# Softmax attention on one core: the scores at the head of each slot, the transposes of P behind them, five buffers for transposed P, and the small products in other slots

## The chip, the cores and the metric

One core of a Trainium2 chip runs the whole kernel as one launch. The metric is the device time in microseconds, the median of several runs. One execution was profiled; every row below is from that execution.

## The reference

Sixteen sequences of 250 rows with 192 numbers go through four steps. First 175 of the 250 rows are kept, by a score. Then comes a linear attention with decay, then softmax attention, then a layer of 16 experts, two of them for each row. The change lies in the third step alone, which per sequence is

```python
q, k, v = split(rms_norm(x) @ w_qkv)            # 12 query heads, 3 key/value heads of 64
q, k = rope(q), rope(k)
attn = softmax(where(causal, q @ k.T / 8, min)) # per query head
h = x + (attn @ v) @ w_out
logits = rms_norm(h) @ w_router                 # what the experts' step begins with
```

## The kernel before

Each engine has its own program, written out by hand, and waits on semaphores for the others. An engine takes its instructions strictly in the order of its program, so a wait at the head of the queue holds back all that stands behind it.

The 175 kept rows of a sequence are two tiles of T = 88 rows. **A batch** is one sequence. It is worked in **six slots** s = 0 to 5 (`for s in range(NPU)`): slots 0 to 2 take the first tile of queries against 88 keys, for the key/value heads 0 to 2 ("narrow"), slots 3 to 5 the second tile against 176 keys ("wide"). A slot has two units e = 0, 1 of two query heads each. `batch(b, ...)` stands once on each engine and says what it does in each slot of batch b. Beside the attention of b it carries the projections of the next batch (`nxt`), the output product of the last one (`prev`) and the router of the one before that (`prev2`). `pair(i)` is an even batch and an odd one after it; the expert choice of four tiles (`group`) is spread over such a pair.

What a slot does, by names and lines:

- TensorE (PE): `project2` (L1487) and `project2_halves` (L1493, L1495) make queries and keys of the next batch, in slots 1 to 4; in slot 5 `values` (L1502) stands in their place. Each waits on `s_turn`, that `rope` of the slot before has read the bank `proj`. `masks` (L1519) writes the causal mask into a bank of `sc3`, and waits for the exponent of unit 0 of the slot before. `scores2` (L1532) adds the scores. `transpose_p` (L1543) transposes P of two slots ago into the one bank `spare_bank`: one part for a narrow slot, two for a wide one, so that slots 5, 0 and 1 have two. `weigh` (L1555) is P times V of three slots ago. `output2` (L1563, 12 matmuls) is the product with `w_out`, twice in a batch. `transpose_xr` (L1479), `transpose_m` (L1572), `route` (L1580) and `count` (L1588 to L1593) are small.
- VectorE (DVE): `peak` (L1155) takes the row maxima of the scores. `share` (L1162, L1166) divides P of the last slot by its sums. `rope` (L1146, L1147) turns what `project2` made in the same slot. `close2` (L1172, L1174) adds an output product to the residual rows. `rms_rows` (L1121) and `rows3` (L1186) scale rows for the next step. `router` has parts 0 to 5 (L1195 to L1236) of small instructions in a chain.
- ScalarE (ACT): `exponent` (L769), `pT_copy` (L781), `oT_copy` (L789), and copies of other products.
- GpSimd (POOL): `rotate` (L592, L593), `stream` (L599), `norm3` (L605, L606), `dispatch` (L611). SyncE (SP) places the rotated queries and keys by 36 DMAs per batch (L440, L444).

The order of the work around the change in `batch` on PE is: transposes of P (which wait on `s_pn`, set by `share`), then projection, mask and scores, then the second part of the transposes, the small products, and `weigh` last. The small products share the bank `misc`.

Of the kernel before, what the change touches and what calls it, by code (L numbers as in the profile page):

```python
# [24 lines left out]
T = (KEEP + 1) // 2  # L25
# [60 lines left out]
def build(nc, a, out):  # L86
# [6 lines left out]
    with ctx:  # L93
# [115 lines left out]
        before = right(attn, "before", [T, T])  # L209
# [4 lines left out]
        causal = right(attn, "causal", [T, T])  # L214
# [3 lines left out]
        xrT = right(attn, "xrT", [128, 2, 2, S])  # L218
        turn_c = right(attn, "turn_c", [128, 2, 2, S])
# [9 lines left out]
        pT = right(attn, "pT", [T, 4, 2 * S])  # L229
# [137 lines left out]
        PBUF = (0, 1, 2, 3, 0, 1, 2, 3, 0)  # L367
# [317 lines left out]
        def _(act):  # L685
# [72 lines left out]
            def exponent(b, s):  # L758


                w = (T, S)[s // NKV]
                if s >= 2:
                    wait_apart(act, s_tp, NPART * b + last_part(s - 2))
                elif not isinstance(b, int) or b:
                    wait_apart(act, s_tp, NPART * (b - 1) + last_part(NPU + s - 2))
                for e in range(2):
                    wait_apart(act, s_shift, NUNIT * b + 2 * s + e + 1)
                    for m in range(2):
                        ins = act.activation(pr[:, s % 2, e, m * w:(m + 1) * w], sc3[0:T, (2 * s + e) % 3, m * w:(m + 1) * w], ACT.Exp,  # L769
                                             bias=shift[:, s % 2, e, m:m + 1], accum_out=den[:, s % 2, e, m:m + 1])  # L770
                    ins.then_inc(s_pr, 1)

            def pT_copy(b, s, part=0):

                q = last_part(s) - 1 if s < NKV else last_part(s) - 2 + part
                act.wait_ge(s_tp, NPART * b + q + 1)
                if q < 4:
                    wait(act, s_pv, NPU * (b - 1) + (6, 5, 5, 6)[q])
                else:
                    act.wait_ge(s_pv, NPU * b + (0, 0, 0, 0, 1, 2, 3, 4, 4)[q])  # L780
                act.copy(pT[:, PBUF[q], :], PT2[0:T, 0:2 * S]).then_inc(s_pT, 1)  # L781
# [38 lines left out]
            def batch(b, u, prev, prev2, nxt, group, gu, turn, weights=None):  # L820

                for s in range(NPU):
                    pb, ps = earlier(b, prev, s, 2)
                    if pb is not None:
                        pT_copy(pb, ps)
# [9 lines left out]
                    if s == 1 and prev2 is not None:  # L835
                        put(prev2, u, gu, turn)
                    if s == 2 and prev2 is not None:
                        logit_copy(prev2, u, group)
                    if s == 5 and weights is not None:
                        weight_exp(weights)  # L840
                    pb, ps = earlier(b, prev, s, 3)
                    if pb is not None:
                        oT_copy(pb, ps)

            def pair(i, gu=0, turn=0, first=False, last=False):

                batch(2 * i, 0, None if first else 2 * i - 1, None if first else 2 * i - 2, 2 * i + 1, i - 1, gu, turn)
                batch(2 * i + 1, 1, 2 * i, None if first else 2 * i - 1, None if last else 2 * i + 2, i - 1, gu, turn,
                      None if first else i - 1)
# [12 lines left out]
            mT_copy(B - 2)  # L862
            pT_copy(B - 1, 5, 1)
# [68 lines left out]
        def _(dve):  # L932
# [312 lines left out]
            def batch(b, u, prev, nxt, nxt2, group=None, gu=0):  # L1245
                for s in range(NPU):
                    peak(b, s)
                    if group is not None and u == 0 and s == 3:
                        router(group, gu, 5)
# [12 lines left out]
                    if s == 5 and prev is not None:  # L1262
                        rows3(prev)
                    if group is not None and u == 1 and s >= 3:
                        router(group, gu, s - 3)
                    if group is not None and u == 0 and s in (0, 2):
                        router(group, gu, {0: 3, 2: 4}[s])

            def pair(i, gu=0, first=False, last=False):

                batch(2 * i, 0, None if first else 2 * i - 1, 2 * i + 1, None if last else 2 * i + 2,
# [5 lines left out]
                batch(2 * i + 1, 1, 2 * i, None if last else 2 * i + 2, None if last else 2 * i + 3, None if first else i - 1, gu)  # L1277
# [11 lines left out]
            share(B - 1, NPU - 1)  # L1289
            close2(B - 1, 0)  # L1290
            for part in (3, 4, 5):
                router(NPAIR - 2, 0, part)
# [72 lines left out]
        def _(pe):  # L1365
# [200 lines left out]
            def transpose_m(b):  # L1566

                pe.wait_ge(SM["m"], b + 1)
                wait(pe, SM["mT"], b)
# [30 lines left out]
            def batch(b, u, prev, prev2, nxt, group=None):  # L1600
                for s in range(NPU):
                    pb, ps = earlier(b, prev, s, 2)
# [24 lines left out]
                    if pb is not None and ps >= NKV:  # L1627
                        transpose_p(pb, ps, 1)
# [194 lines left out]
```

## Time and profile before

| | |
|---|---|
| median of 3 runs | 1128.99 us (1127.56 to 1130.09) |
| the profiled execution | 1131.07 us, its span 1128.8 us |
| PE busy in the span | 894.3 us (79%) |
| DVE, ACT, POOL busy | 542.1 (48%), 416.6 (37%), 380.8 us (34%) |
| attention, first mask to last | 294.2 to 806.6 us |
| of these 512.40 us, busy | PE 420.78, DVE 274.00, ACT 241.37, POOL 146.23 us |
| granted TensorE clock there | 0.84 of full speed |

Matmuls are pipelined, so a busy PE isn't PE at its peak. A granted clock of 1.00 is 2.4 GHz and 0.50 is 1.2 GHz; a stretch that has both shows a mean. The mask matmuls (L1519) come twice in each slot, so the time from the first of one slot to the first of the next is the length of the slot.

### The profile page before, as it was taken

To read this page: it belongs to the slowest core of one execution; us is meant where nothing else is said; L and a number is where in the kernel's file an instruction comes from. 1 tells how busy PE (TensorE), PEld (TensorE's weight loads), DVE (VectorE), ACT (ScalarE), POOL (GpSimd) and SP (SyncE) were. 2 spreads that over 40 slices of the span, in tenths; PEclk is the share of its full clock that TensorE was granted. 3 is DMA by queue.
4 is the path that set the end of the run, shared out by engine and by line. 5 is a ranking of instruction groups with operands and counts; after the bars stand their busy time and mean duration, and the time that the engine had idled before them with its cause. 6 is when DMAs were issued, how large, how long until landed. Compare 5 with 4: busy or idle time off the path is not lost. (4 is left out here: it accounts for less than half of the span.)

```text
span 1128.8 us, 22374 instructions
## 1 busy us (share of the span) xinstructions
PE 894.3 (79%) x6232; PEld 663.2 (59%) x6233; DVE 542.1 (48%) x1767; ACT 416.6 (37%) x1490; POOL 380.8 (34%) x505
## 2 busy tenths in 40 slices
PE   0049999998688877878886888887736999999994
PEld 0038878887466666666665666665523655555562
DVE  4377854565245564645656464564551332323331
ACT  3121211121244553535444353553413444444441
POOL 3146852333212221414224151332252333333333
PEclk9999989999578998979788896987867999999997
DMA  3421243000101111222112120121035323232320
GB/s 98 127 81 50 60 146 146 0 0 1 34 25 39 40 51 45 67 66 58 53 53 62 44 67 24 30 57 35 16 81 189 45 42 45 40 44 43 44 35 4
DMA packets 69328, 61.71 MB, mean 55 GB/s; under 512 B 19524, under 2 KB 64817, under 8 KB 68741
## 3 DMA queue, kind: packets, MB, share of 16 engines
q1 hardware_dynamic: 53317, 48.22, 14.8%
q0 software_dynamic: 14784, 11.86, 6.4%
q10 hardware_dynamic: 1152, 0.80, 0.2%
q8 instruction: 25, 0.41, 0.2%
q14 instruction: 50, 0.41, 0.1%
HBM read 32.13 MB, written 17.26 MB: 44 GB/s over the span
## 5 line engine op out<-in xcount | busy, mean ns | idle before, releaser
L769 ACT ACTIVATE pr<-sc,shift 88x88 f32<-88x88 f32 (+1 forms) x384 | 136.0, 363 | 86.6 <-DVE shift L1155 84.3
L1155 DVE TENSOR_REDUCE shift<-sc 88x2 f32<-88x176 f32 (+1 forms) x192 | 73.7, 423 | 186.1 <-PE sc L1532 185.5
L592 POOL TENSOR_TENSOR rot<-turn_c,turn_s 96x176 f32<-96x176 f32 (+1 forms) x64 | 35.7, 558 | 352.2 <-DVE turn_s L1147 291.9
L672 POOL DMA_INDIRECT out<-ys,stream_rows x60 | 92.8, 1547 | 178.8 <-DVE ys L1344 121.7
L1543 PE MATMUL spare_bank<-ident,pr 88*88 88x88 f32 x576 | 80.9, 269 | 59.3 <-DVE pr L1166 42.0
L1543 PEld LDWEIGHTS spare_bank<-ident,pr 88*88 88x88 f32 x576 | 51.4, 134 | 98.5 <-DVE pr L1166 64.0
L781 ACT COPY pT<-spare_bank 88x352 f32<-88x352 f32 x144 | 65.4, 454 | 113.4 <-PE o_bank L1555 59.8
L1563 PE MATMUL misc<-wout,oT 128*88 128x192 f32 x384 | 90.3, 398 | 0.3 <-ACT logit L806 0.3
L1344 DVE TENSOR_SCALAR ys<-sc,wv_ 128x192 f32<-128x192 f32 x60 | 25.1, 418 | 128.1 <-DMA out<-ys,stream_rows 127.5
L1739 PEld LDWEIGHTS sc<-wdn,hT 128*128 128x128 f32 x360 | 56.9, 189 | 42.1 <-issue 42.1
L1739 PE MATMUL sc<-wdn,hT 128*128 x360 | 74.4, 343 | 7.7 <-DVE ys L1344 6.0
L1563 PEld LDWEIGHTS misc<-wout,oT 128*88 128x88 f32 x384 | 72.9, 198 | 12.5 <-issue 4.8
L1532 PE MATMUL sc<-kT,qT 64*88 64x88 f32 (+1 forms) x768 | 73.4, 318 | 3.4 <-DMA qT<-rot 3.4
L769 ACT ACTIVATION_READ_ACCUMULATOR pr<-sc,shift 88x1 f32 x384 | 75.8, 198 | 0.0
L1166 DVE TENSOR_TENSOR pr<-pr,rden 88x352 f32<-88x352 f32 x144 | 71.0, 519 | 3.3
L611 POOL DMA_INDIRECT rows_d<-send,slot x64 | 65.5, 1023 | 17.8 <-issue 16.7
L1555 PE MATMUL o_bank<-pT,val 88*64 88x176 f32 x576 | 70.7, 357 | 0.1
L1487 PE MATMUL proj<-xrT,w 128*128 128x176 f32 (+1 forms) x256 | 59.8, 362 | 9.6 <-DVE turn_s L1147 8.8
L1532 PEld LDWEIGHTS sc<-kT,qT 64*88 64x88 f32 x768 | 60.1, 181 | 8.8 <-issue 3.8
L901 ACT COPY hT<-sc 128x384 f32<-128x384 f32 x60 | 28.8, 479 | 74.5 <-PE sc L1731 74.5
L1717 PE MATMUL proj<-wgu,xgT 128*128 x120 | 51.4, 510 | 2.8 <-issue 2.7
L1369 PE MATMUL sc<-ident,score 125*8 125x125 f32 x3 | 1.0, 386 | 65.3 <-DMA rowbase<-in_rowbase 41.1
(216 smaller groups left out, 1974.0 us busy)
## 6 DMA issues: line engine op xcount, KB each, us to landing
qT<-rot SPq DMA_DIRECT2D x384, 22.0 KB, 1.8
stream_rows<-rows_d SPq DMA_DIRECT2D x60, 98.0 KB, 1.9
wgu<-in_wgu SPq DMA_DIRECT2D x10, 576.0 KB, 4.0
wdn<-in_wdn SPq DMA_DIRECT2D x2, 2304.0 KB, 11.7
kT<-rot SPq DMA_DIRECT2D x192, 22.0 KB
wgu<-in_wgu SPq DMA_DIRECT2D x2, 1728.0 KB, 9.5
X<-in_x SPq DMA_DIRECT2D x4, 750.0 KB
all_scores<-scores_d SPq DMA_DIRECT2D x4, 488.3 KB
```

The lines of the kernel that those rows point to most:

```text
L611: pool.indirect_dma_start(out=rows_d, out_offset=bass.IndirectOffsetOnAxis(ap=slot[:, u, p, j:j + 1], axis=0), in_=send[:, u, j, :], in_of ...
L672: pool.indirect_dma_start(out=out.rearrange("b t d -> (b t) d"), out_offset=bass.IndirectOffsetOnAxis(ap=xg[:, slot, D:D + 1].bitcast(I32) ...
L769: ins = act.activation(pr[:, s % 2, e, m * w:(m + 1) * w], sc3[0:T, (2 * s + e) % 3, m * w:(m + 1) * w], ACT.Exp, bias=shift[:, s % 2, e, ...
L781: act.copy(pT[:, PBUF[q], :], PT2[0:T, 0:2 * S]).then_inc(s_pT, 1)
L1155: dve.tensor_reduce(shift[:, s % 2, e], src, AX, ALU.max, negate=True).then_inc(s_shift, 1)
L1166: dve.tensor_tensor(p[:, e], p[:, e], over(e), ALU.mult).then_inc(s_pn, 1)
L1487: pe.matmul(proj[0:w, c, 0:S], w3[:, c, lo:lo + w], xrT[:, u, c, :], start=True, stop=False, skip_group_check=True)
L1532: ins = pe.matmul(sc3[0:T, (2 * s + e) % 3, m * w:(m + 1) * w], qT[lo:lo + HD, u, g, m, j * T:(j + 1) * T], kT[lo:lo + HD, u, g, 0:w], sta ...
L1543: ins = pe.transpose(PT2[0:T, n * T:(n + 1) * T], pr[:, s % 2, e, lo:lo + T], ident[0:T, 0:T])
L1555: ins = pe.matmul(o_bank[HD * e:HD * e + HD, 0:S], val[:, u, blk, g * HD:(g + 1) * HD], src, start=blk == 0, stop=blk == j, skip_group_che ...
L1563: ins = pe.matmul(OUT2, oT[:, j, m, :], wout[:, m, :], start=m == 0, stop=m == 5)
L1739: ins = pe.matmul(bank[2][:, 0:D], hT[:, u, m, :], wdn[:, bass.ds(e * (3 * D) + m * D, D)], start=m == 0, stop=m == 2)
```

## The change

On PE, a slot now begins with projection, mask and scores; the transposes of P follow, then `weigh`, then the small products, then the second part of the transposes. `output2` of the first tile goes from slot 0 to slot 1, `count` from slot 1 to 2, `route` from 2 to 3, the second `output2` from 3 to 4. Some of these get a new wait, for `close2` of the first tile. On ACT, `exponent` is split by unit, with the two copies of transposed P ahead of its two units; the exponential of the router (`weight_exp`) moves from slot 5 of an odd batch to slot 1 of an even one, `put` and `logit_copy` one slot later and behind `oT_copy`. On DVE, `close2` goes from slots 0 and 4 to 2 and 5, `rows3` from slot 5 to slot 0 of the next batch, `rms_rows` from 4 to 3, and the parts of the router to other slots. `pT` has five buffers in place of four; the room comes from two constants that now share their place with later tiles.

```diff
-        pT = right(attn, "pT", [T, 4, 2 * S])
+        pT = right(attn, "pT", [T, 5, 2 * S])
...
 # ScalarE, batch
-                    exponent(b, s)
...
+                    pb, ps = earlier(b, prev, s, 2)
+                    if pb is not None:
+                        pT_copy(pb, ps)
+                    exponent(b, s, 0)
                     if pb is not None and ps >= NKV:
                         pT_copy(pb, ps, 1)
+                    exponent(b, s, 1)
+                    if s == 1 and weights is not None:
                         weight_exp(weights)
...
 # VectorE, batch
                     peak(b, s)
                     if s:
                         share(b, s - 1)
                     elif prev is not None:
                         share(prev, NPU - 1)
+                    if s == 0 and prev2 is not None:
+                        rows3(prev2)
+                    if group is not None and u == 0 and s in (0, 3):
+                        router(group, gu, 2 if s == 0 else 4)
                     if 1 <= s <= NGR and nxt is not None:
                         rope(nxt, s - 1)
-                    if s == 0 and prev is not None:
+                    if s == 2 and prev is not None:
                         close2(prev, 0)
-                    if s == 4 and prev is not None:
-                        close2(prev, 1)
-                    if s == 4 and nxt2 is not None:
+                    if s == 3 and nxt2 is not None:
                         rms_rows(nxt2)
                     if s == 5 and prev is not None:
-                        rows3(prev)
...
+                        close2(prev, 1)
+                    if group is not None and u == 0 and s in (1, 4):
+                        router(group, gu, 3 if s == 1 else 5)
+                    if group is not None and u == 1 and s >= 4:
+                        router(group, gu, s - 4)
...
 # TensorE, batch
-                    pb, ps = earlier(b, prev, s, 2)
-                    if pb is not None:
-                        transpose_p(pb, ps)
                     if s == 0 and nxt is not None:
                         transpose_xr(nxt)
                     if s == 1 and prev2 is not None:
-                        pe.wait_ge(s_h2, 2 * prev + 1)
                         transpose_m(prev2)
...
                     scores2(b, u, s)
-                    if pb is not None and ps >= NKV:
-                        transpose_p(pb, ps, 1)
-                    if s == 0 and prev is not None:
+                    pb, ps = earlier(b, prev, s, 2)
+                    if pb is not None:
+                        transpose_p(pb, ps)
+                    wb, ws = earlier(b, prev, s, 3)
+                    if wb is not None:
+                        weigh(wb, u if s >= 3 else 1 - u, ws)
+                    if s == 1 and prev is not None:
+                        if prev2 is not None:
+                            pe.wait_ge(SM["mT"], prev2 + 1)
                         output2(prev, 0)
-                    if s == 1 and group is not None:
-                        pe.wait_ge(SM["mT"], prev2 + 1)
+                    if s == 2 and group is not None:
+                        pe.wait_ge(s_h2, 2 * prev + 1)
                         count(group)
-                    if s == 2 and prev2 is not None:
+                    if s == 3 and prev2 is not None:
                         if group is not None:
                             pe.wait_ge(SM["cum_read"], group + 1)
+                        else:
+                            pe.wait_ge(s_h2, 2 * prev + 1)
                         route(prev2)
-                    if s == 3 and prev is not None:
+                    if s == 4 and prev is not None:
                         if prev2 is not None:
                             pe.wait_ge(SM["logit_in"], prev2 + 1)
                         output2(prev, 1)
-                    pb, ps = earlier(b, prev, s, 3)
-                    if pb is not None:
-                        weigh(pb, u if s >= 3 else 1 - u, ps)
+                    if pb is not None and ps >= NKV:
+                        transpose_p(pb, ps, 1)
```

## Rows read from the trace of the kernel before

**Rows 1.** All mask matmuls: duration min/median/max in ns, first and last start.

```profile
L1519 PE MATMUL sc<-causal_b,ident_b x192: 237/241/372, 294.2 to 806.7; 88*88 88x176 bf16 x192
```

**Rows 2.** By slot, batches 5, 6: length; PE, PEld, DVE, ACT, POOL busy; PEclk; DMA.

```profile
455.40:460.57 5.17, 5.14 (x49) 4.29 (x47) 2.73 (x10) 3.75 (x17) 0.94 (x1) 1.00 0.57 149
460.57:464.65 4.08, 3.49 (x37) 2.61 (x34) 2.06 (x6) 2.41 (x12) 0.67 (x2) 1.00 0.04 17
464.65:468.90 4.25, 3.55 (x41) 2.98 (x39) 2.06 (x6) 1.54 (x9) 3.74 (x6) 1.00 0.20 48
468.90:473.78 4.88, 4.88 (x41) 3.93 (x38) 3.25 (x11) 3.19 (x15) 2.24 (x3) 1.00 0.26 69
473.78:478.99 5.21, 3.09 (x29) 2.17 (x27) 3.66 (x11) 2.21 (x11) 3.17 (x4) 1.00 0.22 58
478.99:484.10 5.11, 2.93 (x32) 2.13 (x31) 4.53 (x15) 2.58 (x10) 2.50 (x5) 1.00 0.16 43
484.10:492.56 8.46, 8.17 (x49) 6.36 (x47) 3.71 (x18) 3.79 (x16) 0.00 (x0) 0.60 0.29 64
...
496.56:504.70 8.14, 4.91 (x40) 3.93 (x38) 3.07 (x10) 2.34 (x12) 2.09 (x4) 0.79 0.17 45
504.70:511.15 6.45, 6.45 (x39) 5.03 (x38) 2.95 (x9) 2.39 (x10) 0.61 (x2) 0.74 0.12 31
...
516.28:520.03 3.75, 2.93 (x32) 2.13 (x30) 2.97 (x11) 2.34 (x10) 3.04 (x5) 1.00 0.13 34
```

**Rows 3.** Waits of PE from 390 to 749 us: total, times, longest.

```profile
PE spare_bank L1543 <- DVE pr L1166: 28.4, 27, 2.9
PE misc L1580 <- DVEq L1230: 13.0, 5, 2.6
PE spare_bank L1543 <- ACT pT L781: 10.3, 15, 2.4
```

**Rows 4.** Timeline of batch 5, slot 4: start, us, engine, line, what, idle before.

```profile
474.43 0.76 PE L1532 MATMUL sc<-kT,qT 64*88 64x176 f32 x8
...
475.32 0.95 DVE L1155 TENSOR_REDUCE shift<-sc 88x2 f32<-88x352 f32 x2 [1.36 <-PE sc L1532]
...
475.96 0.40 ACT L769 ACTIVATE pr<-sc,shift 88x176 f32<-88x176 f32 x1 [2.16 <-DVE shift L1155]
...
476.39 0.95 DVE L1166 TENSOR_TENSOR pr<-pr,rden 88x352 f32<-88x352 f32 x2
...
476.96 0.50 PE L1543 MATMUL spare_bank<-ident,pr 88*88 88x88 f32 x4 [1.33 <-DVE pr L1166]
...
477.27 0.51 DVE L1146 TENSOR_TENSOR turn_c<-proj,turn 128x352 f32<-128x352 f32 x1
...
478.13 0.34 DVE L1172 TENSOR_TENSOR stream_rows<-misc,stream_rows 88x192 f32<-88x192 f32 x1
...
478.26 0.88 PE L1502 MATMUL proj<-w,xrT 128*88 128x192 f32 x4 [0.80 <-DVE turn_s L1147]
```

**Rows 5.** Timeline of batch 5, slot 5, DVE: router part 1, peak, rows3.

```profile
479.68 0.21 DVE L1208 SCALAR_TENSOR_TENSOR pick<-sel,logit 88x64 f32<-88x64 f32 x1
...
481.73 0.95 DVE L1155 TENSOR_REDUCE shift<-sc 88x2 f32<-88x352 f32 x2
...
483.68 0.74 DVE L1186 SCALAR_TENSOR_TENSOR mrow<-stream_rows,rr,norm2w 88x192 f32<-88x192 f32 x2
```

**Rows 6.** Timeline of batch 6, slot 2, DVE: first and last instruction of router part 4.

```profile
499.75 0.21 DVE L1227 TENSOR_TENSOR pos<-misc,run 88x64 f32<-88x64 f32 x1
...
500.58 0.48 DVE L1232 TENSOR_TENSOR sel<-sel,pos 88x64 f32<-88x64 f32 x1
```

**Rows 7.** Timeline of batch 5, PE: weigh, wide, and output2, at the full clock.

```profile
458.57 0.82 PE L1555 MATMUL o_bank<-pT,val 88*64 88x176 f32 x8
...
470.24 2.18 PE L1563 MATMUL misc<-wout,oT 128*88 128x192 f32 x12
```

**Rows 8.** Timeline of SP: the queries' 24 placing DMAs of one batch.

```profile
473.29 16.21 SPq L444 DMA_DIRECT2D qT<-rot  x24
```

More of the change, by code:

```diff
@@ L218, in build @@
         xrT = right(attn, "xrT", [128, 2, 2, S])
+        brief = ExitStack()
+        before = right(brief, "before", [T, T])
+        causal = right(brief, "causal", [T, T])
+        brief.close()
         turn_c = right(attn, "turn_c", [128, 2, 2, S])
@@ L843, in batch @@
                         oT_copy(pb, ps)
+                    if s == 2 and prev2 is not None:
+                        put(prev2, u, gu, turn)
+                    if s == 3 and prev2 is not None:
+                        logit_copy(prev2, u, group)
             def pair(i, gu=0, turn=0, first=False, last=False):
-                batch(2 * i, 0, None if first else 2 * i - 1, None if first else 2 * i - 2, 2 * i + 1, i - 1, gu, turn)
-                batch(2 * i + 1, 1, 2 * i, None if first else 2 * i - 1, None if last else 2 * i + 2, i - 1, gu, turn,
-                      None if first else i - 1)
+                batch(2 * i, 0, None if first else 2 * i - 1, None if first else 2 * i - 2, 2 * i + 1, i - 1, gu, turn,
+                      None if first or isinstance(i, int) and i < 2 else i - 2)
+                batch(2 * i + 1, 1, 2 * i, None if first else 2 * i - 1, None if last else 2 * i + 2, i - 1, gu, turn)
             pair(0, first=True)
@@ L862, in _ @@
             mT_copy(B - 2)
+            weight_exp(NPAIR - 2)
             pT_copy(B - 1, 5, 1)
@@ L1243, in _, with batch @@
             rms_rows(1)
-            def batch(b, u, prev, nxt, nxt2, group=None, gu=0):
+            def batch(b, u, prev, prev2, nxt, nxt2, group=None, gu=0):
                 for s in range(NPU):
                     peak(b, s)
-                    if group is not None and u == 0 and s == 3:
-                        router(group, gu, 5)
                     if s:
@@ L1276, in pair @@
                     rows2(B - 1, 1)
-                batch(2 * i + 1, 1, 2 * i, None if last else 2 * i + 2, None if last else 2 * i + 3, None if first else i - 1, gu)
+                batch(2 * i + 1, 1, 2 * i, None if first else 2 * i - 1, None if last else 2 * i + 2, None if last else 2 * i + 3,
+                      None if first else i - 1, gu)
             pair(0, first=True)
@@ L1289, in _ @@
             share(B - 1, NPU - 1)
+            rows3(B - 2)
+            for part in (2, 3, 4, 5):
+                router(NPAIR - 2, 0, part)
             close2(B - 1, 0)
-            for part in (3, 4, 5):
-                router(NPAIR - 2, 0, part)
             close2(B - 1, 1)
@@ L1568, in transpose_m @@
                 pe.wait_ge(SM["m"], b + 1)
+                pe.wait_ge(s_h2, 2 * b + 2)
                 wait(pe, SM["mT"], b)
@@ L1674, in _ @@
             transpose_p(B - 1, 4, 1)
-            output2(B - 1, 0)
             weigh(B - 1, 1, 3)
             transpose_p(B - 1, 5)
-            pe.wait_ge(s_h2, 2 * B - 1)
+            pe.wait_ge(s_h2, 2 * B - 2)
             transpose_m(B - 2)
@@ L1687, in _ @@
             pe.wait_ge(SM["logit_in"], B - 1)
+            output2(B - 1, 0)
+            pe.wait_ge(s_h2, 2 * B - 1)
             output2(B - 1, 1)
@@ L1691, in _ @@
             route(B - 1)
+            pe.wait_ge(SM["logit_in"], B)
             count(NPAIR - 1)
```

43 lines of the change are left out of this document (15 added, 28 removed).

## The prediction

> **What bounds the kernel now.** I read the page first: its slices show that PE is busy for most of the attention and yet seldom full, and that its granted clock dips again and again there. All masks lie between 294.2 and 806.7 us [rows 1], so sixteen batches take 512 us and every microsecond per batch counts twelve to sixteen times. Next I cut two batches into slots [rows 2]. Batches 5 and 6 run from 455.40 to 520.03, 64.63 us for a pair. The reader is to see two things there. PE is full in slots 0 (5.14 of 5.17) and 3 (4.88 of 4.88), but idle for 0.6 to 2.2 us in the others, and no other engine is near full either. And slots with the same matmuls differ: slot 0 takes 5.17 at PEclk 1.00 (2.4 GHz) and 8.46 at 0.60, slot 3 takes 4.88 and, at 0.74, 6.45. Third, the waits of PE [rows 3]: the transposes of P wait on `share` for 28.4 us in 11 batches, `route` on the router for 13.0 (2.6 each), the transposes on the copies of transposed P for 10.3.
>
> The timeline of one slot says which wait ends last [rows 4]. Scores begin at 474.43, `peak` at 475.32, `share` at 476.39, `rope` at 477.27, and `values` at 478.26, as soon as `rope` has read `proj`; the next mask starts at 478.99. That is a loop of 5.21 us from mask to mask, and every step of it waits on the one before. The transposes wait 1.33 us inside it, but they end before `values` can start. So in slots 1 to 4 the loop is peak, share, rope, projection, and the wait of the transposes costs little of its own.
>
> The clock fell in two places. In slot 5 of batch 5 router part 1 runs from 479.68 to 481.73 and `peak` only behind it [rows 5]; PE is busy 2.93 of 5.11 us, and slot 0 runs at the lower clock: 8.46 - 5.17 = 3.3 us lost. In slot 2 of batch 6 `route` waits 2.6; that slot takes 8.14 against 4.25, of which 1.3 is neither slot 2 of batch 5 nor the wait, and slot 3 takes 1.6 more. Without these 6.2 us the pair would take 58.4.
>
> **The change, part by part, at the full clock.** Lengths are from mask to mask, for batches that have every part.
>
> *Transposes behind the scores.* They leave the queue ahead of the projection, but the projection still waits on `rope` of the slot before. Slot 4 keeps its 5.2, slot 2 goes from 4.25 to 3.95 (the transposes no longer hold the projection after a late copy), slot 3, rid of `output2`, from 4.88 to 4.6: the loop of [rows 4] with a narrow `share`, one multiply of half the 0.95. Slot 5 has no `rope`; from its mask to the next runs 1.4 to the end of scores, 0.1, 0.64 from `peak` to the exponent (475.32 to 475.96), two exponents of 0.4, and 0.3 for the copy that now stands ahead of them: 3.25, against 3.75 in batch 6.
>
> *`output2` of the first tile into slot 1.* Slot 1 has 3.49 of PE work in 4.08. With the 12 matmuls, 2.1 to the next start [rows 7], it is bound by PE: 5.5.
>
> *`rows3` into slot 0, `transpose_m` still at the head of slot 1.* A slack of one slot is gone. After the mask of slot 0: 0.7 to the end of scores, 0.7 that DVE still has of `close2` (1.0 long, now in slot 5: 478.13 to the next step in [rows 4]), `peak` 0.6 and `share` 1.1, `rows3` 0.74 [rows 5], semaphores 0.2, then `transpose_m` 0.3 and the projection 0.6: 5.0. PE itself has but three transposes and a `weigh` of 0.8 there, and stands idle about 1.6. Behind the waiting `transpose_m` stand projection, mask and scores of slot 1, so all engines wait. Where an odd batch ends, router part 1 (2.05) comes between `close2` and `peak`; 1.8 of it shows: 6.85, and PE idles 3.4.
>
> *`count`, `route` and the router in an even batch.* Part 3 now waits for `weight_exp`, which ACT reaches only behind the second exponent of slot 1; it delays `peak` of slot 2 by 1.0 (an estimate: seven instructions like those of [rows 6]). `count` waits for `close2` of its own slot, which DVE does behind `rope`: 0.9 more. Slot 2: 5.85. In slot 3 router part 4 (499.75 to 501.06, 1.3 [rows 6]) stands ahead of `rope`, inside the loop: 4.6 + 1.3 = 5.9. `route` waits on it too, but ends before `rope`.
>
> *What I cost at nothing.* The copies on ACT have room (2.2 to 3.8 busy per slot). POOL's `stream` now waits for the later `close2` and pushes the second `rotate` back by 1 to 3 us; SP is then still placing keys. SP's 24 DMAs take 16.21 us [rows 8], 36 some 24.3, less than any batch here; below 24.3 SP would be the bound. The fifth buffer takes away a wait of ACT for `weigh`. It can't give more than what PE waits on those copies, 10.3 in 11 batches, and not less than nothing; 0.3 of it stands in slot 2. The first three batches lack parts of the router; I count them and the drain behind the last slot at nothing, between -4 and +4 together.
>
> Odd batch: 5.0 + 5.5 + 3.95 + 4.6 + 5.2 + 3.25 = 27.5. Even batch: 6.85 + 5.5 + 5.85 + 5.9 + 5.2 + 3.25 = 32.55. The pair takes 60.05 at the full clock, 1.6 more than the 58.4 of before, and 4.6 less than its 64.63.
>
> **The clock afterwards** decides. Before, slot 0 had `output2` to fill it. Now PE has, from the scores of slot 5 to the projection of slot 1, only transposes, two `weigh` and one set of scores, in 6 to 8 us. That is poorer than the 2.93 busy of 5.11 after which the clock fell [rows 2], and it comes in every batch, where before it came in every second. Slot 1, now with `output2`, then runs at the lower clock. I take 3.3 for each, the nearest row; the ends are 1.7 (half as long) and 4.7 (all of slot 1). In the even batch PE idles 2.6 ahead of `count` and 2.4 around `route`. I take the 2.9 that such a place cost before (1.3 + 1.6); the ends are 1.9 and 5.4 (down to `output2` in slot 4). Pair: 60.05 + 6.6 + 2.9 = 69.55, 4.9 more than before. Twelve batches, 3 to 14, are six such pairs: +29.5. The profiled execution took 1131.07, 2.1 above the median of the runs, so 1160.5 for its like and **1158 us** for the median. With the ends: 65.35 and 74.85 per pair, 1133 to 1190 (with 4 for start and drain 1129 to 1194).
>
> The Trainium skill (TensorE: Matmul & The Clock Gate, Why this matters for your kernels) warns of idle gaps between bursts that are longer than the 2.2 and 2.6 us behind which the clock fell here. By that rule only the 3.4 at the end of an odd batch would cost clock, the pair would be 63.4 and the time 1122; the trace speaks against it, so it stands as a part of rival 1.
>
> **Rivals.** *1. The clock holds.* The pair is 60.05, or 63.4 with one fall, and the time 1101 to 1122: faster. For it: PE is left with gaps more evenly spread, most under 1.6. Against it: slot 5 of batch 5 with gaps of 1.33, 0.8 and 2.2. It decides below 4.6 us of lost clock in a pair (64.63 - 60.05): less than that, and the change gains.
>
> *2. The wait of the transposes was the bound.* Then its 28.4 in 11 batches goes, 41 in sixteen, and six times the 6.2 of lost clock: 1129 - 78 = 1051. For it: it is the largest wait in [rows 3]. Against it: `values` starts on `rope`, not on the transposes [rows 4].
>
> *3. Only the buffer works.* The moved steps cancel, and PE no longer waits on the copies: 10.3 x 16/11 = 15 us, 1114. The Trainium skill (Perfetto Trace Analysis, Optimization Strategy) reads a gap that keeps coming back as a sign of too few buffers, which would favour this one; but what the transposes wait for is the one bank `spare_bank`, and that stays one. It would also be the case in which the reordering doesn't do what it says.
>
> *4. As many falls as before, and as dear.* 60.05 + 6.2 = 66.3, +10 in all: 1139. It lies within the forecast's own range.
>
> **How the numbers follow.** Forecast with rival 4, 1133 to 1192: 0.63. Rival 1: 0.19. Rival 2: 0.07. Rival 3: 0.05. About even (within 0.2%, what a measurement of this kernel can tell from no change, 2.3 us): 0.06. So slower 0.63, same 0.06, faster 0.31. The range must reach into rival 1 to leave out no more than 2 in 10: 1098 to 1192; the forecast's own is 1133 to 1192.
>
> **What would show it.** In the slots of the changed kernel: slot 1 at 5.5 or more and near full on PE; slot 5 near 3.3; slot 4 still 5.2. In the waits: PE at L1572's `transpose_m` waiting on `rows3` (DVE), 1 to 3.5 us per batch, where the waits of transposes on `share` have shrunk; `count` waiting on `close2`. In the clock: below 1.00 at slot 1 of every batch. I'm wrong if slots 2 to 4 fall well under 4 us (then `rope` isn't the loop), or if the clock stays up across slots 0 and 1.

## The result, and the profile after

The changed kernel takes 1164.75 us (median of 4 runs, 1161.22 to 1168.71) against 1129.54 for the kernel before in the same call: ratio 1.031, 95% interval 1.027 to 1.035. It is slower, as forecast (1158), and inside the range. The profiled execution took 1161.22, its span 1158.9; the forecast for its like was 1160.5. It is the fastest of the four, 3.5 under their median.

Where it went is read from the same views as before. First the masks, which answer to [rows 1] (their line is now L1525):

```profile
L1525 PE MATMUL sc<-causal_b,ident_b x192: 237/241/373, 293.4 to 835.4; 88*88 88x176 bf16 x192
```

First to last mask is 542.0 us, 29.5 more than in [rows 1]; the span grew by 30.1. So nearly all of it lies in the attention, and 26.1 of it in batches 3 to 14 (422.57 against 396.45).

Next the slots of batches 5 and 6, columns as in [rows 2]; left out are slots 2 and 5 of each.

```profile
457.05:462.06 5.01, 3.46 (x36) 2.63 (x35) 3.68 (x11) 4.27 (x19) 2.97 (x5) 1.00 0.47 137
462.06:467.24 5.18, 5.18 (x49) 4.45 (x47) 2.06 (x6) 1.56 (x8) 1.65 (x3) 1.00 0.08 20
...
471.26:476.57 5.31, 3.72 (x36) 2.88 (x34) 3.90 (x10) 2.30 (x11) 4.58 (x6) 1.00 0.20 53
476.57:484.66 8.09, 8.09 (x41) 6.20 (x39) 4.46 (x12) 2.19 (x10) 5.14 (x7) 0.58 0.27 70
...
487.84:495.55 7.71, 4.27 (x37) 3.30 (x35) 5.04 (x19) 4.31 (x19) 1.48 (x3) 0.89 0.41 112
495.55:501.52 5.97, 5.97 (x47) 5.07 (x46) 2.06 (x6) 1.51 (x7) 1.07 (x2) 0.85 0.21 73
...
507.03:514.36 7.33, 6.39 (x37) 4.79 (x35) 3.71 (x12) 2.38 (x11) 2.05 (x4) 0.53 0.15 36
514.36:522.41 8.05, 8.05 (x39) 6.13 (x38) 3.54 (x10) 2.20 (x10) 1.07 (x2) 0.58 0.10 27
```

The reader is to see two things. Slot 0, full before, now has PE busy for 3.46 of 5.01 and 4.27 of 7.71. And the granted clock is below 1.00 in slots that PE fills: slot 1 of batch 6, and slot 4 of both batches, where [rows 2] had 5.21 at 1.00 in batch 5. The lengths of all batches from 3 to 14, taken from the starts of the masks, beside the forecast's terms:

| us per slot | 0 | 1 | 2 | 3 | 4 | 5 | sum |
|---|---|---|---|---|---|---|---|
| odd, forecast at full clock | 5.0 | 5.5 | 3.95 | 4.6 | 5.2 | 3.25 | 27.5 |
| odd, after, shortest of six | 5.02 | 5.17 | 4.03 | 4.75 | 5.13 | 3.16 | 27.3 |
| odd, after, mean | 5.67 | 7.31 | 4.03 | 5.01 | 6.47 | 3.35 | 31.8 |
| odd, before, mean | 5.49 | 4.02 | 4.21 | 4.88 | 5.40 | 5.55 | 29.6 |
| even, forecast at full clock | 6.85 | 5.5 | 5.85 | 5.9 | 5.2 | 3.25 | 32.55 |
| even, after, shortest of six | 6.46 | 5.97 | 5.10 | 6.91 | 6.08 | 3.16 | 33.7 |
| even, after, mean | 7.90 | 7.88 | 5.41 | 7.42 | 6.83 | 3.16 | 38.6 |
| even, before, mean | 8.46 | 4.00 | 8.39 | 6.55 | 5.24 | 3.87 | 36.5 |

Batch 3 ran wholly at 1.00 and is the forecast's odd batch to within 0.35 in each slot; every batch from 4 to 14 lost clock somewhere. The pair is 70.4 on the average (forecast 69.55).

The waits of PE in 11 batches, as in [rows 3] (engine, line, what it waited for: total, times, longest):

```profile
PE misc L1579 <- DVE mrow L1190: 29.4, 11, 4.6
PE proj L1493 <- DVE turn_s L1151: 17.7, 17, 1.6
PE misc L1595 <- DVEq L1177: 10.5, 5, 2.3
PE misc L1587 <- DVEq L1234: 4.2, 5, 1.0
PE spare_bank L1549 <- ACT pT L783: 3.7, 12, 1.7
```

The 28.4 of transposes on `share` are gone. In their place `transpose_m` waits 29.4 for `rows3`, once per batch, and the projection 17.7 for `rope`. The wait in slot 0 of batch 5, by the timeline (start, duration, engine, line):

```profile
458.30 0.58 DVE L1159 TENSOR_REDUCE shift<-sc 88x2 f32<-88x176 f32 x2
...
459.01 1.40 DVE L1170 TENSOR_TENSOR pr<-pr,rden 88x352 f32<-88x352 f32 x2
...
459.44 0.58 POOL L601 TENSOR_TENSOR H<-H,stream_rows 88x192 f32<-88x192 f32 x1
...
460.33 0.73 DVE L1190 SCALAR_TENSOR_TENSOR mrow<-stream_rows,rr,norm2w 88x192 f32<-88x192 f32 x2
...
461.12 0.51 PE L1579 MATMUL misc<-ident,mrow 88*96 88x88 f32 x4 [1.41 <-DVE mrow L1190]
...
461.46 0.77 PE L1493 MATMUL proj<-xrT,w 128*96 128x176 f32 x4
```

`peak`, `share`, `rows3`, `transpose_m`, projection stand one behind the other as the forecast wrote them. But `rows3` also waits for POOL's `stream`, which the later `close2` holds back. Here `stream` runs beside `share`, whose two steps take 1.40 (0.96 in batch 7). From batch 7 on `rows3` itself waits for `stream`, some 0.8 in each of batches 7, 9, 11 and 13:

```profile
DVE mrow L1190 <- POOL H L601: 3.1, 4, 0.8
```

In these four `transpose_m` waits 2.26 to 2.31 instead of 1.4, and slot 1 behind it takes 8.31 to 8.45 at 0.58 or 0.59; in batches 2, 3 and 5, with 1.4, slot 1 kept 1.00 (5.17). Slots 0 and 1 of batch 7:

```profile
525.58:531.34 5.76, 3.45 (x37) 2.59 (x35) 3.33 (x11) 4.29 (x19) 3.53 (x5) 1.00 0.44 126
531.34:539.65 8.31, 8.31 (x48) 6.57 (x46) 2.05 (x6) 1.55 (x8) 1.39 (x3) 0.59 0.07 19
```

### The profile page after: what moved, and what is told of

Its sections match the earlier page's. It is cut to its first block, busy times and chain, and to the rows that moved or that the text cites. A ratio compares the mean times of both kernels' runs of the same rounds, so it can differ in the third digit from the quotient of the medians.

```text
span 1158.9 us, 22477 instructions
## 1 busy us (share of the span) xinstructions
PE 926.3 (80%) x6232; PEld 686.3 (59%) x6233; DVE 547.0 (47%) x1767; ACT 413.2 (36%) x1490; POOL 384.9 (33%) x505
## 4 chain that ended last, share of the span: by engine, by line
PE 44%; DMA 20%; DVE 14%; issue 12%; SPq 4%; POOL 3%; DVEq 1%; ACT 1%; POOLq 1%; ACTq 0%
DMA out<-ys,stream_rows 17%; PE misc L1569 8%; PE sc L1538 5%; PE proj L1493 4%; PE sc L1392 4%; PE proj L1499 3%; DVE shift L1159 3%; PE o_bank L1438 3%; PE o_bank L1561 3%; PE spare_bank L1549 3%; PE sc L1415 2%; SPq L385 2%; PE proj L1427 2%; DVE pr L1170 1%; PE misc L1415 1%
## 5 line engine op out<-in xcount | busy, mean ns | idle before, releaser
L1569 PE MATMUL misc<-wout,oT 128*88 128x192 f32 x384 | 96.1, 417 | 0.9 <-DVEq L1177 0.6
L1493 PE MATMUL proj<-xrT,w 128*128 128x176 f32 (+1 forms) x256 | 64.7, 384 | 31.8 <-DVE turn_s L1151 31.2
L1569 PEld LDWEIGHTS misc<-wout,oT 128*88 128x88 f32 x384 | 76.5, 208 | 21.5 <-issue 11.8
L1350 DVE TENSOR_SCALAR ys<-sc,wv_ 128x192 f32<-128x192 f32 x60 | 25.1, 418 | 125.5 <-DMA out<-ys,stream_rows 124.9
L1538 PE MATMUL sc<-kT,qT 64*88 64x88 f32 (+1 forms) x768 | 79.4, 337 | 3.3 <-DMA qT<-rot 3.3
L1561 PE MATMUL o_bank<-pT,val 88*64 88x176 f32 x576 | 76.7, 381 | 1.4 <-ACT oT L791 0.3
L1549 PEld LDWEIGHTS spare_bank<-ident,pr 88*88 88x88 f32 x576 | 54.1, 137 | 38.0 <-issue 31.5
L1170 DVE TENSOR_TENSOR pr<-pr,rden 88x352 f32<-88x352 f32 x144 | 74.4, 543 | 3.3
L1538 PEld LDWEIGHTS sc<-kT,qT 64*88 64x88 f32 x768 | 66.0, 196 | 8.2 <-issue 2.6
L1493 PEld LDWEIGHTS proj<-xrT,w 128*128 128x128 f32 (+1 forms) x256 | 45.4, 216 | 38.4 <-DVE turn_s L1151 37.3
L601 POOL TENSOR_TENSOR H<-H,stream_rows 88x192 f32<-88x192 f32 (+1 forms) x32 | 21.6, 676 | 112.2 <-DVEq L1177 112.2
L905 ACT COPY hT<-sc 128x384 f32<-128x384 f32 x60 | 28.7, 478 | 75.0 <-PE sc L1743 75.0
```

The source lines that it names most:

```text
L1170: dve.tensor_tensor(p[:, e], p[:, e], over(e), ALU.mult).then_inc(s_pn, 1)
L1493: pe.matmul(proj[0:w, c, 0:S], w3[:, c, lo:lo + w], xrT[:, u, c, :], start=True, stop=False, skip_group_check=True)
L1538: ins = pe.matmul(sc3[0:T, (2 * s + e) % 3, m * w:(m + 1) * w], qT[lo:lo + HD, u, g, m, j * T:(j + 1) * T], kT[lo:lo + HD, u, g, 0:w], sta ...
L1549: ins = pe.transpose(PT2[0:T, n * T:(n + 1) * T], pr[:, s % 2, e, lo:lo + T], ident[0:T, 0:T])
L1561: ins = pe.matmul(o_bank[HD * e:HD * e + HD, 0:S], val[:, u, blk, g * HD:(g + 1) * HD], src, start=blk == 0, stop=blk == j, skip_group_che ...
L1569: ins = pe.matmul(OUT2, oT[:, j, m, :], wout[:, m, :], start=m == 0, stop=m == 5)
```

## Experiments

Medians of the kernel before differ a little from call to call (1125.8 to 1131.4), so ratios to it are compared. Slots are in the columns of [rows 2].

**Which part loses.** First the halves of the change. e1 takes the kernel before and adds only the place of the transposes and of `weigh` behind the scores, the split exponent and the fifth buffer:

```diff
-                    pb, ps = earlier(b, prev, s, 2)
-                    if pb is not None:
-                        transpose_p(pb, ps)
...
                     scores2(b, u, s)
+                    pb, ps = earlier(b, prev, s, 2)
+                    if pb is not None:
+                        transpose_p(pb, ps)
+                    wb, ws = earlier(b, prev, s, 3)
+                    if wb is not None:
+                        weigh(wb, u if s >= 3 else 1 - u, ws)
```

> The kernel before with one half of the change: scores first, transposes of P and weigh behind them, the exponents split, five buffers; output2, count, route, close2, rows3 and the router stay in the slots of before. Theory A (rope sets the slots, and the moves of the small products cost the time): no more than 1% either way, 1118 to 1141 us; slot 4 stays at 5.1 to 5.2 and slot 0 at 5.2 when the clock is full. Theory B (the transposes behind the scores starve PE or hold up the exponents, and that costs the time): 1155 to 1170 us, as the whole change.

Measured: 1111.61, ratio 0.988 (0.984 to 0.992), somewhat below theory A's 1118 and far from theory B. Its waits of PE in the stretch of [rows 3]:

```profile
PE proj L1505 <- DVE turn_s L1150: 23.4, 11, 2.2
PE misc L1583 <- DVEq L1233: 8.5, 6, 1.4
```

The 28.4 us of waiting transposes have become 23.4 us in which `values` waits for `rope`, 2.1 in each slot 4, and slot 4 keeps its 5.2 (slot 0 doesn't: 5.8 at the full clock). The loop is what the forecast said. But the move isn't worth nothing: slot 2 of the even batches goes from 8.39 to 5.53 on the average, as `route`'s wait falls from 2.6 to 1.4 and less clock is lost behind it.

e2 is the other half: the small products, `close2`, `rows3` and the router in their new slots, the transposes and the four buffers as before.

```diff
-                    if s == 0 and prev is not None:
+                    if s == 1 and prev is not None:
                         output2(prev, 0)
-                    if s == 5 and prev is not None:
-                        rows3(prev)
+                    if s == 0 and prev2 is not None:
+                        rows3(prev2)
```

> The other half alone: output2, count, route, close2, rows3, rms_rows, the router, put, logit_copy and weight_exp in their new slots; transposes of P ahead of the projection, exponents and four buffers as before. Theory A: most of the loss is here, 1150 to 1180 us, with transpose_m waiting for rows3 in slot 1 of every batch. Theory B: within 1% of the kernel before, 1118 to 1141 us.

Measured: 1161.23, ratio 1.032 (1.024 to 1.039), as much as the whole change loses. The halves don't add up, though: 16 gained and 34 lost would make 18, and the change loses 35. In e2 the transposes of P stand ahead of `transpose_m` and wait 25.8 us for `share` in the stretch of [rows 3], and it waits 10.6 for `rows3`; in the changed kernel, where they stand behind it, it waits 29.4. e5 is the kernel before with the fifth buffer alone:

```diff
-        pT = right(attn, "pT", [T, 4, 2 * S])
+        pT = right(attn, "pT", [T, 5, 2 * S])
```

> The kernel before with the fifth buffer for transposed P (and the tables moved to make room for it) as its only edit. Theory A, transposes wait for the one bank of the transposed P and for `share`, so a buffer behind that bank gives nothing: within 0.5% of before, 1124 to 1133, and PE's wait for the copies of transposed P stays near 10 us in 11 batches. Theory B (rival 3 of the forecast), the copies wait for a buffer: 15 us less, 1110 to 1116, and that wait falls under 3 us.

Measured: 1123.30, ratio 0.997 (0.992 to 1.001). Its waits of PE, in the stretch of [rows 3]:

```profile
PE spare_bank L1545 <- DVE pr L1168: 34.0, 26, 2.9
PE misc L1582 <- DVEq L1232: 13.0, 5, 2.6
...
PE spare_bank L1545 <- ACT pT L783: 2.7, 2, 2.3
```

Theory A has the time (to a ratio within 0.5%), theory B has the wait. The wait on the copies does fall, from 10.3 to 2.7, so the buffer was what those copies waited for; but the wait on `share` grows from 28.4 to 34.0 in its place. The shorter wait ahead of a later one gave hardly any time back here.

**The head of slot 1.** e3 is the changed kernel with `transpose_m` just ahead of `output2` instead of at the head of slot 1, and its copy on ACT behind the first exponent.

```diff
-                    if s == 1 and prev2 is not None:
-                        transpose_m(prev2)
...
                         if prev2 is not None:
+                            transpose_m(prev2)
                             pe.wait_ge(SM["mT"], prev2 + 1)
                         output2(prev, 0)
```

> The changed kernel with transpose_m taken from the head of slot 1 to just ahead of output2 in the same slot, and its copy behind the first exponent. Theory A (the wait of transpose_m at the head of the queue holds up projection and scores, and empties PE so that the clock falls): slot 0 goes from 5.0 to 7.7 us down to 3.5 to 6, some of it comes back in slot 1, where output2 now waits for the copy; 1130 to 1155 us. Rival (PE would stand idle in slot 0 whatever heads the queue): within 0.5% of the changed kernel, 1159 to 1171 us.

Measured: 1115.50, ratio 0.989 (0.985 to 0.992), so 4.1% under the changed kernel (0.9887 / 1.0311), and a larger gain than the 1130 to 1155 that were expected. Batch 5, slots 0, 1, 3 and 4:

```profile
441.61:444.72 3.11, 2.96 (x33) 2.31 (x32) 2.78 (x9) 3.02 (x14) 1.45 (x3) 1.00 0.66 194
444.72:450.93 6.21, 5.67 (x52) 4.77 (x50) 2.96 (x9) 2.83 (x14) 3.18 (x4) 1.00 0.11 30
...
454.96:460.27 5.31, 3.73 (x37) 2.88 (x34) 3.90 (x10) 2.30 (x11) 4.58 (x6) 1.00 0.17 45
460.27:465.45 5.18, 5.13 (x40) 3.96 (x38) 3.58 (x11) 2.20 (x10) 4.05 (x5) 1.00 0.30 78
```

Slot 0 is 3.11 instead of 5.01 and PE is nearly full in it (2.96). Slot 1 is longer by the wait for the copy; slots 0 and 1 together fall from 10.2 to 9.3, and the clock holds in all six slots of this batch. e12 asks the same in a kernel in which the other waits are shortened (e11, further below): `transpose_m` back to the head of slot 1.

```diff
+                    if s == 1 and prev2 is not None:
+                        transpose_m(prev2)
...
-                            transpose_m(prev2)
```

> The kernel e11 with transpose_m, and ACT's copy behind it, put back to the head of slot 1 as in the changed kernel. If the head of slot 1 is what the change lost by, also where every other wait is gone, slot 0 grows from 3.1 to about 5 in every batch and slot 1 runs at the lower clock (8 instead of 6.3) in most: 3 to 4 per batch, 40 to 60 more than e11. If it was only the sum of many stalls that brought the clock down, slot 1 keeps the clock and the loss is 1 to 1.5 per batch (slot 1 gets the copy's wait back): 10 to 25 more than e11.

Measured: 1098.99, against 1057.54 for e11 in the same call: 41.5 more. Slots 0 and 1 of batch 7, first of e11, then of e12:

```profile
483.67:486.70 3.03, 2.98 (x32) 2.27 (x31) 2.52 (x9) 3.00 (x14) 1.30 (x3) 1.00 0.16 37
486.70:493.00 6.30, 5.68 (x53) 4.78 (x51) 3.77 (x9) 2.94 (x14) 3.64 (x5) 1.00 0.48 137
```

```profile
493.73:499.49 5.76, 3.45 (x36) 2.59 (x35) 3.32 (x11) 4.27 (x19) 3.52 (x5) 1.00 0.46 127
499.49:507.81 8.32, 8.32 (x49) 6.64 (x47) 2.44 (x6) 1.56 (x8) 1.69 (x3) 0.59 0.08 23
```

The wait lengthens slot 0 by 2.7 and, behind it, slot 1 runs at 0.59. Six odd batches average 28.7 against 25.1, and in batches 3 and 5, where slot 1 keeps 1.00 as in the changed kernel, the loss is 0.9. So the head of slot 1 costs this much also where slots 2 to 5 of the odd batches run at the full clock.

**Is it the idle PE, or the wait itself?** e4 puts matmuls without a use into the wait of the changed kernel: 14 in odd and 26 in even batches, ahead of `transpose_m`. They add nothing to the outputs.

```diff
+                        pe.wait_ge(s_h2, 2 * prev2 + 2)
+                        fill((26, 14)[u])
                         transpose_m(prev2)
```

> The changed kernel with idle time filled: ahead of transpose_m, 14 (odd batch) or 26 (even batch) bf16 mask-sized products of 88 columns into unused columns of the bank misc, whose results nobody reads. They compute nothing for the output. Theory A (slot 1 takes 8.3 us in place of 5.2 because PE stood idle or nearly so before it and its clock fell): PEclk 1.00 in slot 1 of nearly every batch, slot 1 at 5.2, 3 us less in some twelve batches, 1120 to 1140 us; slot 4 stays as it is. Rival (the lower clock has another cause, or slot 1 is slow for itself): slot 1 stays near 8.3, and the fill can only add, 1160 to 1190 us.

Measured: 1148.34 (1132.32 to 1153.60, four runs too far apart for a ratio), between the two theories. The fourteen take 0.74 us together, so the fill was short. Slots 0, 1 and 4 of batch 7:

```profile
525.08:530.68 5.60, 4.07 (x50) 3.24 (x49) 3.33 (x11) 4.29 (x19) 3.36 (x5) 1.00 0.42 120
530.68:535.85 5.17, 5.17 (x48) 4.45 (x46) 2.06 (x6) 1.56 (x8) 1.56 (x3) 1.00 0.07 20
...
544.85:552.95 8.10, 8.10 (x40) 6.17 (x38) 3.86 (x12) 2.19 (x10) 5.67 (x8) 0.58 0.26 67
```

Slot 0 is nearly as long as in the changed kernel (5.60 against 5.76), yet slot 1 now keeps 1.00 in batches 7, 9, 11 and 13 (5.17), where the changed kernel had 8.31 to 8.45. In the profiled execution batches 3 to 14 take 13.2 us less, and slot 1 of the odd batches gives 12.8 of them. In the even batches the fill didn't do it: slot 1 has a clock of 0.57 to 0.82 in all six, which theory A didn't expect. So the odd batches speak for PE's idleness rather than the wait's place in the order, but not beyond doubt: in e6, below, slot 1 of batches 9 and 11 kept 1.00 without a fill behind waits of 2.25 and 2.27, and lost it in batches 3 and 5 behind 1.41. The fall of slot 4 stays, and asks for a cause of its own.

**The loop, and slot 4.** If peak, share, rope, projection is the loop, `rope` ahead of `share` takes `share` out of it. Three kernels do that, e6 on the changed one, e7 on e1, e8 on e3 (in e6 and e8 `rope` so also goes ahead of router part 4 in an even batch):

```diff
                     peak(b, s)
+                    if 1 <= s <= NGR and nxt is not None:
+                        rope(nxt, s - 1)
                     if s:
                         share(b, s - 1)
...
-                    if 1 <= s <= NGR and nxt is not None:
-                        rope(nxt, s - 1)
```

> The changed kernel with DVE's `rope` called ahead of `share` in each slot. Theory L, the loop peak, share, rope, projection sets slots 2 to 4: they get shorter by the share, 0.65 to 1.1 us each, until PE is full (slot 2 of an odd batch from 4.03 to about 3.4, slot 3 from 4.75 to about 4.0, slot 4 from 5.13 to about 4.8); with 1.5 to 2 us per batch and the clock's dips as they are, 1164 becomes 1130 to 1142. Theory N, the slots are set by what PE waits for behind the scores, or by the sum of DVE's work: slots keep their lengths within 0.2 us and the time stays in 1158 to 1170; or the later share pushes the transposes and the time grows.

> The kernel e1 (before, with the transposes of P and `weigh` behind the scores; 1112 us) with DVE's `rope` ahead of `share`. Theory L: slots 1, 2 and 4 of an odd batch fall from 4.08, 4.03 and 5.2 to about 3.5, 3.4 and 4.6 (slot 3 is full on PE and keeps 4.84), the even batch gains the same: 1.5 to 2 us per batch, 1080 to 1090. Only here can the transposes' place pay, as they no longer wait for `share` at the head of the slot. Theory N: slots as in e1, 1107 to 1117.

> The kernel e3 (the changed kernel with transpose_m behind the scores of slot 1; 1116 us) with DVE's `rope` ahead of `share`. Theory L: slots 2, 3 and 4 shorten as in the changed kernel with the same edit, 1.5 to 2 us per batch at the full clock, 1083 to 1095; more if the even batches keep their clock, since PE is then fuller. Theory N: as e3, 1108 to 1122.

Measured: e6 1136.82, ratio 1.007 (1.002 to 1.012); e7 1094.08, 0.967 (0.964 to 0.971); e8 1089.27, 0.966 (0.961 to 0.972). Each is 2.0 to 2.3% under the kernel it was made from. Theory L holds for the slots, in sizes too: in the odd batches of e8 slots 2, 3 and 4 average 3.38, 4.06 and 4.90, against 4.03, 5.01 and 5.53 in e3. e6 and e8 lie in its ranges, e7 misses its 1080 to 1090. There slots 1, 2 and 4 of the odd batches fall to 3.38, 3.57 and 4.08, but slots 5 and 0 grow from 4.81 and 6.76 to 5.62 and 7.33, so that batches 3 to 14 of the profiled execution take 376.0 against 377.3 in e1. In e6 the even batches grow from 38.6 to 39.9.

Slot 4's fall seems to come from the same place. In batch 5 of the changed kernel, slot 3:

```profile
470.91 0.59 POOL L601 TENSOR_TENSOR H<-H,stream_rows 88x192 f32<-88x192 f32 x1 [4.44 <-DVEq L1177]
...
471.69 1.00 POOL L613 DMA_INDIRECT rows_d<-send,slot  x1 [0.19 <-issue]
...
473.87 1.08 DVE L1170 TENSOR_TENSOR pr<-pr,rden 88x352 f32<-88x352 f32 x1
...
474.00 0.56 POOL L594 TENSOR_TENSOR rot<-turn_c,turn_s 128x176 f32<-128x176 f32 x1
...
474.88 0.51 DVE L1150 TENSOR_TENSOR turn_c<-proj,turn 128x352 f32<-128x352 f32 x1
...
475.88 0.86 PE L1493 MATMUL proj<-xrT,w 128*128 128x176 f32 x4 [1.59 <-DVE turn_s L1151]
```

`stream` waits for the later `close2`, two dispatches stand behind it, and so the second `rotate` starts just beside `share`. That `share` takes 1.08 instead of 0.52: longer by the 0.56 of the `rotate`. `rope` and the projection come late by as much, slot 3 is 5.31 instead of 4.75, PE waits 1.59, and slot 4 runs at 0.58. In the kernel before no `share` took over 0.55; in the changed one `share` is stretched in slot 3 of batches 5, 7, 9, 11 and 13 (0.79 to 1.08), the odd batches from 3 on in which slot 4 lost clock, and not in batch 3, where it didn't. The Trainium skill (SBUF — State Buffer, SBUF: two separate sides) says that a VectorE instruction with two inputs in SBUF and a GpSimd instruction that reads SBUF take turns at a shared pair of ports, and that one of them waits for the other's whole length. The sum 0.52 + 0.56 = 1.08 agrees with that in batch 5. In the other four it doesn't: `share` takes 0.79 to 0.80 and the first step of `rotate` 0.68 to 0.70, so both are longer, neither by the whole of the other.

The stretch alone doesn't settle slot 4, though. Batch 2 of the changed kernel has the slot 3 of batch 3 (4.75, unstretched, PE's waits in slots 2 and 3 both 1.02), and yet its slot 4 is

```profile
380.44:388.55 8.11, 8.11 (x41) 6.11 (x38) 2.86 (x7) 2.20 (x10) 2.14 (x4) 0.58 0.14 35
```

And e3 has the same stretch in the odd batches from 5 to 13 and keeps 1.00 in slot 4 of all five. What does settle it is the loop: with `rope` ahead of `share` these two waits fall to 0.3 or 0.4 there, and slot 4 of every odd batch from 3 to 13 takes 4.90, in e6 and in e8. The stretch by itself, apart from the loop's own waits, wasn't tried.

**The even batches.** e8 still has 36.6 per even batch beside 25.0 per odd one. Its waits from batch 3 to the head of batch 14, beside those for the copy of m and for `rope`:

```profile
PE sc L1525 <- ACT pr L771: 12.5, 6, 3.2
PE misc L1595 <- DVEq L1177: 9.4, 5, 2.3
PE misc L1587 <- DVEq L1234: 9.4, 5, 2.1
```

These are slot 1's mask (waiting for the exponent of slot 0, whose `peak` stands behind router part 1), `count` on `close2`, `route` on router part 4. e9 moves the router of the even batch by about a slot, and `count`, `route` and ACT's copies for it with it; e10 does the same to e3, without `rope` ahead:

```diff
-                    if group is not None and u == 0 and s in (0, 3):
-                        router(group, gu, 2 if s == 0 else 4)
...
+                    if group is not None and u == 0:
+                        for part in ((1,), (2,), (), (3, 4), (5,), ())[s]:
+                            router(group, gu, part)
...
-                    if s == 2 and group is not None:
+                    if s == 3 and group is not None:
                         pe.wait_ge(s_h2, 2 * prev + 1)
                         count(group)
```

> The kernel e8 with the router's steps of the even batch one slot later, each behind a step that PE already has work beside: part 1 in slot 0 behind rows3, part 2 in slot 1, `count` in slot 3 (close2 of the first tile is over by then), parts 3 and 4 at the end of slot 3, `route` and its copy in slot 4. Theory W, the even batches' three waits of PE (masks on exponent 2.1, count on close2 1.5 to 2.2, route on router part 4 1.4 to 2.1) and the clock that falls behind them are what separates an even batch (36) from an odd one (25): an even batch falls to 26 to 28, six to seven pairs give some 8 to 10 us each, 1020 to 1040. Theory F, an even batch has more to do and its clock would fall anyway: 33 or more per even batch, 1065 to 1089.

> The kernel e3 (transpose_m late, rope behind share) with the same later router as in e9. Theory W: even batches fall from 34 to 40 to 28 to 29 while odd batches keep 27: 1050 to 1070 beside e3's 1116. Theory F: 1095 to 1116. Beside e9 it prices the order of rope and share where the clock holds: 2 us per batch by theory L, 25 to 35 in all.

Measured: e9 1052.36, ratio 0.937 (0.933 to 0.940); e10 1093.71, 0.970 (0.964 to 0.976). Theory W holds for most: even batches go from 36.6 to 29.6 in e9, short of the 26 to 28 expected, and the time misses its 1020 to 1040. e10 ended near theory F's 1095: its even batches did fall, from 36.2 to 31.7, but its odd ones rose from 27.2 to 28.6, as slot 4 lost clock in three of six. Beside each other they price `rope` ahead of `share` at 41 us, not 25 to 35, for it also keeps the clock of slot 4. Slots 3 and 4 of batch 5, first of e10, then of e9:

```profile
461.20:466.51 5.31, 3.72 (x36) 2.88 (x34) 3.90 (x10) 2.30 (x11) 4.58 (x6) 1.00 0.17 45
466.51:474.62 8.11, 8.11 (x41) 6.17 (x38) 4.11 (x12) 2.20 (x10) 5.49 (x7) 0.58 0.27 70
```

```profile
440.74:444.85 4.11, 3.73 (x37) 2.88 (x35) 3.49 (x9) 2.75 (x13) 3.31 (x5) 1.00 0.23 61
444.85:449.75 4.90, 4.90 (x41) 4.05 (x39) 4.39 (x11) 2.29 (x12) 4.18 (x6) 1.00 0.22 55
```

e11 tried to take what e9 has left, the copy of m (up to 2.2) and a late `route` (mostly 0.9 to 1.0):

```diff
-                        for part in ((1,), (2,), (), (3, 4), (5,), ())[s]:
+                        for part in ((), (1, 2), (3,), (4,), (5,), ())[s]:
```

> The kernel e9 (1052 us) with three of the even batch's router steps moved once more: part 1 from slot 0 to slot 1, behind `share`, part 3 from slot 3 to slot 2, and ACT's copy for it ahead of slot 2's copies. In e9 slot 1 of an even batch takes 8.2 to 9.9 instead of 6.3, with output2 waiting 2.2 for the copy of transposed m, which stands behind an exponent that waits for a peak behind part 1; slot 4 takes 6.5 instead of 4.9, with route 0.9 late. Theory W (these two waits make what is left): even batches fall from 28 to 33 to 26 to 27, the time to 1030 to 1040. Theory S: the placing of queries and keys on SP now is the bound (scores waited 1.3 for it in two batches of e9), batches stay at 26 or more on the average: 1043 to 1055.

Measured: 1057.54, ratio 0.939 (0.934 to 0.943), no better than e9, and outside both ranges. It isn't SP: odd batches average 25.05, under the 26 of theory S. Nor does theory W hold. Slots 3 and 4 of batch 8:

```profile
521.74:526.83 5.09, 3.36 (x37) 2.51 (x35) 4.69 (x17) 2.83 (x12) 2.40 (x4) 1.00 0.14 37
526.83:535.53 8.70, 8.70 (x48) 6.95 (x46) 5.42 (x16) 2.38 (x11) 2.52 (x4) 0.61 0.14 35
```

Slot 1 did shorten, from 9.22 to 8.29 on the average. But router part 3 at the end of slot 2 makes the next `peak` and `rope` late by a microsecond; slot 3 grows from 4.06 to 5.00, and slot 4 behind it from 6.23 to 8.97. A microsecond at the wrong place cost 3.7.

e9 is the version that beats both kernels: 6.3% under the kernel before, and by 0.937 / 1.031 some 9% under the changed one.

## Why the prediction was right, and where it was not

- *The loop sets slots 1 to 4.* Held: e1 turned one wait into the other, e6 to e8 shortened the slots by `share`. That no other engine is near full was too flat a reading: DVE is busy 4.53 of 5.11 us in slot 5 of batch 5 [rows 2], with router part 1.
- *The lengths at the full clock.* Held: 27.3 for the shortest odd slots against 27.5. For even batches no slot sum at the full clock exists; slot 2, forecast at 5.85, is 5.41 on the average and was too dear by 0.4.
- *`transpose_m` at the head of slot 1.* Held: a wait in each batch, 1.4 to 4.6 (forecast 1 to 3.5), `rows3` its end. e3 and e12 give it 4.1% each way. Slots 0 and 1 of the odd batches lose 3.7 by it on the average. Worked out at the full clock, the wait is 0.9 of that in batches 3 and 5 and about 1.6 in the others (5.76 + 5.17 against 9.3 in e3); the rest is clock.
- *The price of the clock.* The sum was nearly right and the place half wrong, which is luck. The forecast put 3.3 into slot 1 of every batch and 2.9 into slots 2 and 3 of an even one. Measured against the full-clock terms, slot 1 loses 1.8 in odd and 2.4 in even batches (batches 3 and 5 lost none), slots 2 and 3 of an even batch 1.1, slot 0 0.7 and 1.05, and slot 4, which "keeps its 5.2", loses 1.3 and 1.6. So odd batches lose 4.3 (forecast 3.3), even ones 6.05 (forecast 6.2).
- *Costed at nothing: `stream` and the second `rotate`.* This step failed. The forecast let the late `rotate` stand beside SP's placing only. It missed that `rows3` waits for `stream`, so that `transpose_m` waits 2.3 instead of 1.4 in batches 7, 9, 11 and 13, the odd ones from 3 on that lost slot 1's clock, and that `rotate` beside `share` makes `share` 0.3 to 0.6 longer in slot 3.
- *Slot 4 keeps its 5.2.* This failed too: 6.47 and 6.83 on the average, by the clock. The waits on `rope` in slots 2 and 3 belong to it, as e6 and e8 show; the stretch of `share` is no sufficient cause and no needed one.
- *The transposes behind the scores, and the buffer.* Their time was put at 0.3 in slot 2 and a gain in slot 5. e1 measured 1.2%; the missing term is mostly clock that an even batch no longer lost in slot 2 (8.39 to 5.53).
- *The pair of before.* 64.63 was taken from batches 5 and 6. The mean of six pairs is 66.1, and the pair after is 70.4 instead of 69.55, so the forecast's +29.5 for batches 3 to 14 was 26.1; start and drain, counted at nothing, gave the other 4.0 of the span, at the very end of their -4 to +4. That these misses cancelled in the profiled executions is luck. The medians lie 35.2 apart, as the profiled execution of before was 1.5 above the median of this call and that of after 3.5 below.
- *Rivals.* Rival 1 (the clock holds) fell: 0.81 in batches 3 to 14 against 0.86. Rival 2 (transposes the bound) fell with e1, which gained 16 us, not 78. Rival 3 (the buffer) fell with e5, whose ratio of 0.997 isn't clear of 1, and not 15 us less. Rival 4's price was too low by 4 per pair. The warning of the Trainium skill (TensorE: Matmul & The Clock Gate, Why this matters for your kernels), by which 1122 was worked out, wasn't the bound here: slot 4 of batch 5 ran at 0.58 behind waits of 1.02 and 1.59.

What stays open is what tips slot 4 while the loop's waits are there. In e3 and e10 batch 5 has the same lengths in slots 0 to 3, 3.1, 6.2, 4.0 and 5.31; then slot 4 took 5.18 at 1.00 in one and 8.11 at 0.58 in the other. No run told that apart.

## What to carry to other kernels

Before a small step is moved to the head of an in-order queue, write down what makes its input and what stands behind it: here four transposes of 0.5 us together cost 4% of the kernel at the head of slot 1, against a place just ahead of `output2`. Price a wait of the matmul engine by the granted clock of the stretch that follows it, not by its own length alone; of what `transpose_m` cost an odd batch, little more than a third was the wait. And look for the loop rather than for the largest wait: the largest one (28.4) gave 1.2% when it went, while a swap of two calls in the loop gave 2.0 to 2.3% in e6 to e8, and about 3.5% between e10 and e9.

## What the runs showed of the hardware

The granted clock fell behind waits as short as 1.02 and 1.59 us when one followed the other, and a stretch then ran some 3 us longer (8.09 instead of 5.13). It isn't fixed by these waits: behind 1.02 and 1.02 the same slot took 8.11 at 0.58 in batch 2 of the changed kernel and 5.13 at 1.00 in batch 3. Fourteen small bfloat16 matmuls, 0.74 us in all, went with a clock of 1.00 in the four odd batches of e4 whose slot 1 the changed kernel ran at 0.58 or 0.59. And a two-input VectorE step that met a GpSimd step took the length of both in one place (1.08 for 0.52 and 0.56), and 0.79 to 0.80 in four others.
